# Order of gathers and scatters on GpSimd in the last pass of a graph network

## The diff under test

In turn g of the last pass's loop on GpSimd, the four gathers of chunk g+4 are issued ahead of the four scatters of chunk g. In the last four turns there is nothing to gather, and in passes 0 and 1 there is nothing to scatter, so these stay as they were. No other engine's program changes.

```diff
             for g in range(min(4, EM)):
                 gathers(g, g % 2)
             for g in range(EM):
+                if g + 4 < EM:
+                    gathers(g + 4, g % 2)
                 if s == 2:
                     scatters(g, g % 2)
-                if g + 4 < EM:
-                    gathers(g + 4, g % 2)
```

## The computation

```python
N_NODES = 50000
D_IN, D_HID, D_OUT = (128, 256, 128)
def sage_conv(h, Ws, Wn, b):
    agg = jax.ops.segment_sum(h[edge_src], edge_dst, num_segments=n)
    h_neigh = agg * inv_deg
    return h @ Ws + h_neigh @ Wn + b
h = jax.nn.relu(sage_conv(x, Ws0, Wn0, b0))      # pass s = 0
h = jax.nn.relu(sage_conv(h, Ws1, Wn1, b1))      # pass s = 1
h = jax.nn.relu(sage_conv(h, Ws2, Wn2, b2))      # pass s = 2, the last pass
...
x = x + _L3_gnn_ref(h, src, dst, ...)            # the sum is the output
```

## Where the time went without the edit

| what | value |
|---|---|
| time, median of 3 runs | 7635.19 us (7630.66 to 7643.65) |
| the profiled execution's own time | 7628.53 us |
| its span | 7626.6 us |
| first gather of the last pass starts at | 6903.64 us |
| GpSimd busy in 7200 to 7400 us | 107.99 us (110 instructions) |
| TensorE busy there | 96.09 us, granted clock 0.74 |
| VectorE busy there | 56.38 us |
| ScalarE busy there | 9.62 us |
| DMA engines there | share 0.37, 109 GB/s |
| GpSimd's scatters waiting for VectorE's `result`, 7100 to 7600 us | 159.6 us, 34 times |
| VectorE's `weigh` waiting for the gathers, 7100 to 7600 us | 302.7 us, 34 times |

### Its profile

How to read it: one execution, slowest core, us unless ns; L and a number is a source line. 1 busy time by engine, 2 the same in 40 slices (tenths; PEclk the granted TensorE clock), 3 DMA queues, 4 the chain that set the end, 5 groups by cost and what they waited for, 6 DMA issues and landing times. The chain is left out here.

```text
span 7626.6 us, 101500 instructions
## 1 busy us (share of the span) xinstructions
PE 5082.7 (67%) x25189; PEld 3574.3 (47%) x25189; DVE 4519.8 (59%) x12620; ACT 2957.4 (39%) x6468; POOL 3784.6 (50%) x3700
## 2 busy tenths in 40 slices
PE   0788855757857577456344444799999788885444
PEld 0566644435444354354233444577777544453222
DVE  4455547878978788567665444566666433473222
ACT  0566642434625346245200222566666433331000
POOL 3777653553735537215567887000000277564555
PEclk9989967979979799678756766899999999997777
DMA  2455355528255283344143333454445466794333
GB/s 69 146 167 126 117 165 174 186 67 255 92 158 173 76 247 92 103 155 134 51 124 99 62 62 54 153 192 185 185 183 198 150 214 214 244 347 152 105 109 98
DMA packets 775306, 1121.40 MB, mean 147 GB/s; under 512 B 116892, under 2 KB 405932, under 8 KB 774990
## 3 DMA queue, kind: packets, MB, share of 16 engines
q1 hardware_dynamic: 382380, 647.70, 25.7%
q0 software_dynamic: 142192, 236.74, 12.1%
q10 hardware_dynamic: 250516, 234.62, 9.1%
HBM read 547.64 MB, written 578.72 MB: 148 GB/s over the span
## 5 line engine op out<-in xcount | busy, mean ns | idle before, releaser
L1367 POOL DMA_INDIRECT source_rows<-hp_table,idxE x980 | 975.5, 995 | 452.0 <-issue 295.3
L2192 POOL COPY sagen_x_kept<-sagen_rx 128x512 f32<-128x512 f32 x98 | 85.8, 914 | 1168.5 <-DVE sagen_fin L2292 1127.6
L2565 DVE TENSOR_TENSOR sage_gw<-sage_ring,invdeg 128x1024 f32<-128x1024 f32 (+1 forms) x147 | 154.0, 1048 | 780.8 <-DMA sage_ring<-hidden_table,idxS 474.9
L2143 PE MATMUL bysrc_ps<-bysrc_r,bysrc_same 128*128 128x128 f32 x1568 | 294.1, 374 | 355.7 <-ACT bysrc_r L591 351.2
L2477 POOL DMA_INDIRECT sage_ring<-hidden_table,idxS x392 | 393.5, 1004 | 189.1 <-issue 116.2
L2713 PE MATMUL sage_psA<-ident,sage_gw 128*128 128x128 f32 x980 | 181.2, 340 | 439.3 <-DVE sage_gw L2565 438.8
L2143 PEld LDWEIGHTS bysrc_ps<-bysrc_r,bysrc_same 128*128 128x128 f32 x1568 | 285.0, 285 | 365.0 <-issue 357.5
L2639 ACT ACTIVATE sage_new<-sage_psO,bcol 128x512 f32<-128x512 f32 x147 | 101.0, 687 | 804.3 <-PE sage_psO L2732 804.3
L2732 PE MATMUL sage_psO<-sage_agg,Wn 128*128 128x512 f32 x784 | 411.0, 628 | 0.0
L1551 POOL TENSOR_TENSOR msg_gw<-source_rows,alpha 128x512 f32 (+1 forms) x147 | 151.0, 1046 | 439.6 <-PE msg_psA L1804 311.7
L2713 PEld LDWEIGHTS sage_psA<-ident,sage_gw 128*128 128x128 f32 x980 | 143.1, 175 | 464.5 <-DVE sage_gw L2565 464.2
(11 more groups left out here) (410 smaller groups left out, 15436.2 us busy)
## 6 DMA issues: line engine op xcount, KB each, us to landing
hp_table<-chain_hp SPq DMA_DIRECT2D x294, 256.0 KB, 2.7
msg_hd<-hp_table SPq DMA_DIRECT2D x294, 256.0 KB, 2.8
hp_table<-msg_rows ACTq DMA_DIRECT2D x245, 256.0 KB, 4.6
r_x_table<-sagen_rx SPq DMA_DIRECT2D x98, 512.0 KB, 2.6
hidden_table<-sagen_h0row SPq DMA_DIRECT2D x98, 512.0 KB, 2.8
hidden_table<-sagen_h1row SPq DMA_DIRECT2D x98, 512.0 KB, 4.2
hidden_table<-sage_rows ACTq DMA_DIRECT2D x98, 512.0 KB, 4.1
msg_extra<-x_of_dst_T SPq DMA_DIRECT2D x147, 256.0 KB, 4.1
```

What stands on the lines that cost most here:

```text
L1367: pool.indirect_dma_start(out=rows[:, m * K4 + k, :], out_offset=None, in_=c.HP[l], in_offset=bass.IndirectOffsetOnAxis(ap=column(c.idxE, ...
L2143: last = pe.matmul(ps[b][:, k, :], same[b][:, e, k * P:(k + 1) * P], r[b][:, e, :], start=(e == 0), stop=(e == K4 - 1))
```

## Timing with the edit

Change in run time: -2.6%.

| | before | after |
|---|---|---|
| time, median | 7639.18 us (7630.66 to 7643.65, 4 runs) | 7439.59 us (7437.86 to 7446.71, 4 runs) |
| ratio after / before, 95% interval | | 0.9742 (0.9725 to 0.9759) |
| span of the profiled execution | 7626.6 us | 7436.2 us |
| first gather of the last pass starts at | 6903.64 us | 6912.16 us |
| last pass: GpSimd's first DMA in it to the end of the span | 7626.6 - 6902.18 = 724.4 us | 7436.2 - 6910.70 = 525.5 us |

The kernel is 199.6 us faster by the medians, and the last pass alone is 198.9 us shorter in the two profiles. The spans differ by 190.4 us only, because in the profile of after the last pass begins 8.5 us later; the program ahead of it is the same, and in the profiles of all the kernels told of here that pass began between 6898.4 and 6914.5 us.

The account below looks back on a forecast made before the run. A closed loop through GpSimd's gathers, not a busy engine, bounds the last pass; 44 turns save 186 us at 10.45 us each, plus some 12 us at the start, near 198 us: 7438 us, 8 in 10 between 7415 and 7475.

Parts of the forecast that it names:

- 0.15 us a turn: Last pass: allowance for indirect DMAs slowed by starting under `weigh`, 2.00 us rather than 0.95; at most 1.05 us a turn.
- a closed loop: Last pass: scatters wait for `result`, run behind `weigh` of g+3, which waits for gathers GpSimd issued last; 14.68 us a turn.
- GpSimd's wait of 4.66 us: Last pass, each turn: GpSimd idle while the last gather lands, is weighed and the result added; would fall inside its work.
- landing 2.77 us, weighed 1.22 us, result added: Last pass: the parts the prediction named for GpSimd's idle time ahead of the scatters, 4.66 us in all.
- GpSimd's own issue: Last pass: becomes the limit, four scatters 5.21 us and four gathers 5.09 us, together 10.3 us; other engines need less.
- 12 us to the start: Start of the last pass: chunk 4 is gathered ahead of the first scatters, some 12 us earlier.
- nothing to the tail: End of the last pass: about as long, with one more group of scatters but the loop's wait gone.
- Its way to a slower kernel: Software queue: mixed gathers and scatters hold each other up, GpSimd stalls over 4.4 us a turn; chance of slower 0.02.
- The 7660 us: Whole kernel: time predicted if GpSimd stalled 5 us a turn from gathers and scatters mixed in one software queue.

## Looking back

### Why the prediction was right

Main cause of the measured outcome: before, GpSimd's last instructions before each group of scatters were the very gathers that these scatters had to wait for, through their landing and VectorE's `weigh` (which scales the gathered rows) and `result` (which adds the residual to the rows of an earlier chunk, the ones to be scattered). GpSimd stood still for 4.66 us of a turn of 14.68 us. With the gathers of the chunk four ahead issued first, the data that `result` waits behind were asked for a whole turn earlier, the wait is 0.30 us, the ordinary gap, and the turn is 10.43 us. Over 44 turns that is 645.98 - 459.00 = 187.0 us of the last pass's 198.9 us.

That the forecast of 7438 us came within 2 us of the measured 7439.59 us is in part luck. The last pass began anywhere between 6898.4 and 6914.5 us in the six profiles, with the same program ahead of it, and the 0.15 us a turn was chosen from between 0 and 1.05 us, where 0.15 us is worth 7 us in all. The terms below are what was right.

Point by point:

- The prediction said that a closed loop (gather landed, weighed, result added, scattered, next gather) bounds the pass, not a busy engine, and that GpSimd's wait of 4.66 us goes when its gathers are issued a turn earlier. Confirmed by degrees: with two of the four gathers moved ahead instead of four, 2.13 us of the wait stayed and a turn took 12.16 us, between 14.68 and 10.43. Each of the two gathers moved ahead was worth about its own 1.27 us, which is what filling idle time gives. The parts named in the forecast (landing 2.77 us, weighed 1.22 us, result added) come to about 4.66 us by chance: 0.95 us of the landing lies under the gather's own issue, and 0.94 us passes from the end of `result` (7210.48 + 0.68 = 7211.16 us) to the scatter at 7212.10 us. The forecast used the whole 4.66 us as a row shows it, so the sum did not suffer.
- It said that GpSimd's own issue then becomes the limit, at 10.3 us for eight indirect DMAs. Confirmed: in the changed kernel GpSimd waits for nothing between 7000 and 7350 us but the gaps of 0.30 us between its DMAs, and with two of the eight taken out a turn took 8.14 us. TensorE and VectorE can therefore go that fast. TensorE's granted clock did rise in 7200 to 7400 us, from 0.74 to 0.84 (1.2 and 2.4 GHz are its two levels, so this is a larger share of time at the upper one), and its busy time per turn fell from 96.09 x 14.68 / 200 = 7.05 us to 122.96 x 10.43 / 200 = 6.41 us. No run was made to say why it rose, and it was not what made the turn shorter: the loop of before runs through GpSimd, the DMA engines and VectorE alone.
- It allowed 0.15 us a turn for scatters that start under `weigh`. Measured: 10.43 - 10.3 = 0.13 us. The third scatter of a turn took 1.10 us rather than 0.98 in the turn shown, and the pass's 196 scatters took 200.1 us in all against 194.7 us before, the gathers 190.4 against 190.5 us. How much this costs hangs on where the landing falls: `weigh` starts 7213.21 - 7210.31 = 2.90 us after the last gather's start and ends soon after the third scatter has begun; one of the last scatters, which began 0.39 us after `weigh`, took 1.69 us.
- It gave 12 us to the start and nothing to the tail. Measured: from the first gather of the pass to the last one of chunk 4, 38.15 us before and 26.36 us after, 11.8 us less; from the last gather of chunk 48 to the end, 38.8 and 38.7 us. 187.0 + 11.8 + 0.1 = 198.9 us.
- Its way to a slower kernel, gathers and scatters holding each other up in the software queue, did not show: in every order tried there is 0.30 us between any two DMAs of GpSimd where it did not wait for VectorE, and from the start of a chunk's last gather to `weigh` it took 2.89 us in the median of chunks 4 to 48, against 2.86 us before. The 7660 us given for it leave out the 12 us saved at the start; with them its own sum is about 7650 us.

What the prediction did not say, and the runs add: it could be read as if the link on VectorE were the whole matter, so that cutting it there would do as well. It does not. With GpSimd's old order and `result` put ahead of `weigh` on VectorE, the kernel took 7517.43 us, 11.95 us a turn: the old loop over one chunk turned into one over two chunks of 24 us, which holds the scatters, the gathers behind them, the landing and TensorE's work. With both orders changed the last pass took 527.8 us, no less than with the gathers ahead alone (525.5 us). Of the orders run, only the one on GpSimd leaves it no wait. What stays open is why with VectorE's order alone changed every second chunk landed late, with 4.2 to 4.9 us from the start of its last gather to `weigh` rather than 2.8 to 3.3 us. The rows point at SyncE's loads of the own rows: in every chunk that VectorE found late, there and in a few chunks of the kernel with both orders changed (4.2 to 5.5 us), SyncE finished issuing these loads between 1.1 us before and 2.5 us after the start of the last gather, and in the chunks that came in time (5 to 47, in the kernels before and after and in the three with changed orders) at least 2.6 us before or 3.3 us after it. No run moved the loads, so this is a coincidence in time and not a shown cause.

### What to carry to other kernels

Where one in-order engine both fetches ahead and puts results out, look at what its next blocking wait hangs on: if it is the fetch that it has just issued, the landing of that fetch is not hidden, however many chunks ahead it is, and issuing the next fetch ahead of the waiting store buys back the wait, up to what there is to issue in it. Size the gain of a turn as the old turn minus the sum of that engine's own instructions and gaps, and check that no other engine needs more than this sum. Before moving the link to another engine, follow it round: it may come back one chunk later.

### What the runs showed of the hardware

- An indirect DMA that starts on GpSimd under `weigh` does not finish until 0.8 to 0.9 us after `weigh` has ended. Before, `weigh` ended at 6875.96 + 1.23 = 6877.19 us and the gather begun at 6876.01 ended at 6878.01, 0.82 us later. After, `weigh` ended at 7214.44 and the scatter begun at 7214.19 ended at 7215.29, 0.85 us later. In the run with VectorE's order changed alone:

```profile
7212.59 1.22 DVE L2565 TENSOR_TENSOR sage_gw<-sage_ring,invdeg 128x1024 f32<-128x1024 f32 x1 [7.51 <-DMA sage_ring<-hidden_table,idxS]
7213.24 1.44 POOL L2495 DMA_INDIRECT out_dram<-sage_rows,canonI  x1 [0.31 <-issue]
```

  7213.81 and 7214.68, 0.87 us later. In the last passes of the six profiles 191 indirect DMAs start under a `weigh`, and 189 of them end 0.81 to 0.94 us after it. So it costs up to 1.05 us, or nothing, by phase alone. The other two, both in the run with half of the scatters, start 0.02 and 0.03 us after `weigh` and are not held up; there `weigh` is the longer by 0.05 us:

```profile
7112.53 1.28 DVE L2565 TENSOR_TENSOR sage_gw<-sage_ring,invdeg 128x1024 f32<-128x1024 f32 x1 [1.76 <-DMA sage_ring<-hidden_table,idxS]
7112.55 0.97 POOL L2477 DMA_INDIRECT sage_ring<-hidden_table,idxS  x1 [0.30 <-issue]
```

  The other way round there is next to no cost: `weigh` starts under an indirect DMA that is already going 200 times in the six profiles and takes 1.20 to 1.23 us as always, but for one of 1.25 us that starts 0.01 us after the DMA. `result`, whose first input is in PSUM, holds no DMA up: 44 indirect DMAs start under it in the six profiles, and they take 0.95 to 1.02 us. At the end of the changed kernel a scatter starts under it and takes its usual time:

```profile
7417.06 0.69 DVE L2593 TENSOR_TENSOR sage_rows<-sage_psO,sage_xd 128x512 f32<-128x512 f32 x1 [2.12 <-DMA out_dram<-sage_rows,canonI]
7417.30 0.98 POOL L2495 DMA_INDIRECT out_dram<-sage_rows,canonI  x1 [0.30 <-issue]
```

  The Trainium skill, page SBUF — State Buffer, section Who interferes with whom, says that a VectorE instruction with two inputs in SBUF contends with a GpSimd instruction that reads SBUF, that one with at most one input there does not (outside its two-port modes), and that whichever starts first blocks the other for the whole of its instruction. The traces agree with it where `weigh` is first: it reads both inputs from SBUF and holds the DMA up until it is done, and `result`, which reads one, does not. They do not show it where the DMA is first. In the changed kernel every `weigh` from chunk 4 on starts under a DMA, and yet the median from the last gather's start to `weigh` is 2.89 us against 2.86 us before, and `weigh` is no longer than before. No run took `weigh` away, so this is read from the rows and not shown by an experiment.
- GpSimd's rate of issue sets the turn of the changed kernel: undisturbed, an indirect DMA of 128 rows occupies it for 0.95 to 1.02 us, with 0.30 us before the next, for gathers of 1 KB rows and scatters of 512-byte rows alike.
